# Similarity adds moved to VectorE, kept-row transposes placed behind the third half unit

## The edit

VectorE adds the kept rows to the sum of x and the transposes out of PSUM, into `sig2` in SBUF; the statistics, the gate's product and ScalarE's centring read x1 there. The gate's difference is centred, so that the margin can be taken from x1 without its mean removed. The first mixing stands earlier in TensorE's queue, with 33 instead of 37 warm-up matmuls. The down weights' low parts (`split_down`) are made by VectorE behind the ranking, not by GpSimd in between. `mixed_at` and `placed_at` set where, within segment b, TensorE transposes and counts batch b + 1: behind n = 0 and 1 in segment 0, and in segments 1 and 2 behind the third and fourth half unit (before: the first and second). The second layer norm's scale and the sort on GpSimd, and the centring on ScalarE, move with `placed_at`. Cut to its core:

```diff
-    WARM = (13, 6, 5, 3, 10)
+    WARM = (13, 10, 10)
...
+        def mixed_at(b):
+
+            return G * SEGMENTS[b][0] + (2 if b else 0) if b < B - 1 else None
+
+        def placed_at(b):
+
+            return mixed_at(b) + 1 if b < B - 1 else None
...
                 pe.wait_ge(kept_ready, t + 1)
                 for r in range(R):
-                    pe.matmul(mix_ps[:, r, :], ident[:, :], sig2[:, r, :], start=False, stop=False, skip_group_check=True)
-                for r in range(R):
                     for s in range(R):
                         mm = pe.matmul(mix_ps[:, r, P * s:P * (s + 1)], sig2[:, s, P * r:P * (r + 1)], ident[:, :],
                                        start=False, stop=True, skip_group_check=True)
...
                 for n in range(first, end + 2):
                     if n < end:
                         up(n, expert[n // G])
+                    if n == mixed_at(b):
+                        mix_kept(b + 1)
                     ahead = n // G + 1 if n % G == G - 1 and n // G + 1 in units else None
                     if ahead is not None:
                         transpose_x(ahead)
                     if first <= n - 1 < end:
                         transpose_h(n - 1)
+                    if n == placed_at(b):
+                        count_before(b + 1)
                     if n == end and drawn_early(b + 1):
                         transpose_x(units[-1] + 1)
                     if first <= n - 2:
@@ -413,11 +425,6 @@
                         subtract_x(units[-1] + 1)
                     if ahead is not None and not late(ahead) and not whole(ahead):
                         subtract_x(ahead)
-                    if b < B - 1:
-                        if n == first:
-                            mix_kept(b + 1)
-                        if n == first + 1:
-                            count_before(b + 1)
 
             pe.wait_ge(zeros_ready, 1)
             keep_warm(WARM[0])
@@ -425,18 +432,16 @@
             similarities(0)
             project(1)
             similarities(1)
+            pe.wait_ge(const_ready, 1)
+            mix_x(0)
             project(2)
             keep_warm(WARM[1])
+            mix_kept(0)
             similarities(2)
-            pe.wait_ge(const_ready, 1)
+            project(3)
+            count_before(0)
             keep_warm(WARM[2])
-            mix_x(0)
-            mix_kept(0)
-            keep_warm(WARM[3])
-            project(3)
-            keep_warm(WARM[4])
             similarities(3)
-            count_before(0)
             for i in range(PIECES):
                 pe.wait_ge(w_in[i], 32)
             pe.wait_ge(sim_copied, R * B)
...
             def centre(t):
                 act.wait_ge(mean_ready, t + 1)
                 for i in range(R * t, R * (t + 1)):
-                    ins = nc.scalar.activation(rows[:, i, XC:XC + D], mix_ps[:, i % R, :], ACT.Identity,
+                    ins = nc.scalar.activation(rows[:, i, XC:XC + D], sig2[:, i % R, :], ACT.Identity,
                                                bias=minus_mean[:, i:i + 1])
                     ins.then_inc(row_ready, 1)
+
+            def centre_gate():
+
+                act.wait_ge(gate_apart, 1)
+                nc.scalar.activation(gate_sb[:, 1, :], gate_sb[:, 0, :], ACT.Identity, scale=-0.5 / D,
+                                     accum_out=gate_mean[:, :]).then_inc(gate_meant, 1)
+                act.wait_ge(gate_meant, 1)
+                nc.scalar.activation(gate_diff[:, :], gate_sb[:, 0, :], ACT.Identity, scale=0.5,
+                                     bias=gate_mean[:, 0:1]).then_inc(gate_ready, 1)
 
...
                 for n in range(first, end + 2):
-                    if b < B - 1 and n == first + 1:
-                        centre(b + 1)
                     if n < end:
                         silu_of(n)
-                        if not late(n // G):
-                            u_of(n)
+                    if n == placed_at(b):
+                        centre(b + 1)
+                    if n < end and not late(n // G):
+                        u_of(n)
                     ahead = n // G + 1 if n % G == G - 1 and n // G + 1 in units else None
                     if ahead is not None:
                         x_hi(ahead)
@@ -628,9 +644,8 @@
                     if b == 0 and n == 1:
                         split_down(6)
                         split_down(7)
-                    if b < B - 2 and n == first + 2:
+                    if b < B - 2 and n == placed_at(b) + 1:
                         mix_ln1(b + 2)
-                    if b < B - 2 and n == first + 2:
                         sigmoid2(b + 2)
 
             copy_projections(0)
...
             def stats2(t):
+
                 dve.wait_ge(mixed_ready, t + 1)
                 for i in range(R * t, R * (t + 1)):
-                    n = step(nc.vector.bn_stats(stat2[:, i, :], mix_ps[:, i % R, :]))
+                    nc.vector.tensor_tensor(sig2[:, i % R, :], sig2[:, i % R, :], mix_ps[:, i % R, :],
+                                            ALU.add).then_inc(x1_added, 1)
+                for i in range(R * t, R * (t + 1)):
+                    dve.wait_ge(x1_added, i + 1)
+                    n = step(nc.vector.bn_stats(stat2[:, i, :], sig2[:, i % R, :]))
...
             def route(t):
                 if t == 0:
-                    dve.wait_ge(gate_diff_ready, 1)
+                    dve.wait_ge(gate_ready, 1)
                     dve.wait_ge(tokens_ready, 2)
                 for i in range(R * t, R * (t + 1)):
-                    dve.wait_ge(row_ready, i + 1)
                     if i:
                         dve.wait_ge(vector_step, steps[0])
                     step(nc.vector.scalar_tensor_tensor(
-                        out=gate_prod[:, :], in0=rows[:, i, XC:XC + D], scalar=1.0, in1=gate_diff[:, :],
+                        out=gate_prod[:, :], in0=sig2[:, i % R, :], scalar=1.0, in1=gate_diff[:, :],
                         op0=ALU.mult, op1=ALU.mult, accum_out=rows[:, i, MARGIN:MARGIN + 1]))
...
+            def split_down(i):
+                dve.wait_ge(d_hi_ready, i + 1)
+                nc.vector.tensor_tensor(d_lo[:, DP * i:DP * (i + 1)], d_raw[:, DP * i:DP * (i + 1)],
+                                        d_hi[:, DP * i:DP * (i + 1)].bitcast(F32), ALU.subtract).then_inc(d_lo_ready, 1)
+
...
-            ahead = (2, 3, 2, 0)
+            ahead = (1, 2, 2, 0)
             for t in range(B):
                 last = t == B - 1
                 keep_top(t)
                 for n in range(ahead[t]):
                     rank(t + 1, n)
                 stats2(t)
-                if not last:
-                    rank(t + 1, ahead[t])
                 placed = route(t)
                 destinations(t, placed)
-                for n in range(ahead[t] + 1, 0 if last else ROUNDS):
+                for n in range(ahead[t], 0 if last else ROUNDS):
                     rank(t + 1, n)
 
             units = SEGMENTS[-1]
             first, end = G * units[0], G * (units[-1] + 1)
+            for i in range(PIECES):
+                split_down(i)
             x_lo(units[0])
             for n in range(first, end + 2):
                 if n < end:
...
             split_gate_up(0)
             scale_of_x(0)
+            pool.wait_ge(gate_in, 16)
+            nc.gpsimd.tensor_tensor(gate_sb[:, 0, :], gate_sb[:, 0, :], gate_sb[:, 1, :], ALU.subtract).then_inc(gate_apart, 1)
             split_gate_up(1)
             split_gate_up(2)
 
             pool.wait_ge(kept_ready, 1)
             split_gate_up(3)
+            rstd_of_x1(0)
+            sort_rows(0)
+            scale_of_x(1)
             split_gate_up(4)
-            pool.wait_ge(gate_halved, 1)
-            nc.gpsimd.tensor_tensor(gate_diff[:, :], gate_sb[:, 0, :], gate_sb[:, 1, :],
-                                    ALU.subtract).then_inc(gate_diff_ready, 1)
-            rstd_of_x1(0)
-            scale_of_x(1)
-            sort_rows(0)
             split_gate_up(5)
+            scale_of_x(2)
+            pool.wait_ge(kept_ready, 2)
             split_gate_up(6)
-            split_gate_up(7)
-            pool.wait_ge(kept_ready, 2)
-            scale_of_x(2)
-            for i in range(3):
-                split_down(i)
 
             for b in range(B):
                 units = SEGMENTS[b]
                 first, end = G * units[0], G * (units[-1] + 1)
                 for n in range(first, end + 2):
-                    if b < B - 1 and n == first + 1:
+                    if n == placed_at(b):
                         rstd_of_x1(b + 1)
-                        if b == 0:
-                            scale_of_x(3)
-                            split_down(3)
                     if n < end and not late(n // G):
                         h_of(n)
-                    if b < B - 1 and n == first + 1:
+                    if n == placed_at(b):
                         sort_rows(b + 1)
+                        if b == 0:
```

(31 more changed lines are left out.)

## The program it belongs to

```python
sim  = einsum(Q, K) / (sqrt(d) * H)                       # Q = ctx Wq, K = ctx Wk
keep = sim >= top_k(sim, 76)[-1]
A    = sigmoid(sim) * keep
x1   = x + (1 - g) * layernorm(x) + g * 0.5 * (A + A.T)   # g = sigmoid(gamma_raw)
z    = layernorm(x1)
e, p = argmax(softmax(z @ gate_w.T)), max(softmax(...))
out  = x1 + p * ((silu(z @ w_gate[e].T) * (z @ w_up[e].T)) @ w_down[e].T)
```

## The kernel as it stood

| | before |
|---|---|
| time, median of 3 runs | 160.93 us (160.57 to 161.86) |
| profiled execution: its time, and the span of its trace | 160.89 us, span 159.1 us |
| busy PE (TensorE) | 130.5 us, 82% |
| busy DVE (VectorE) | 88.3 us, 55% |
| busy ACT (ScalarE) | 81.5 us, 51% |
| busy POOL (GpSimd) | 79.2 us, 50% |
| chain that ended last: PE, DVE, POOL | 63%, 13%, 10% |
| load of a sorted unit, issue to landing | 2.1 us |

### One profiled run, no edit

How to read it: one execution, slowest core, us unless ns; L and a number is a source line. 1 busy time by engine, 2 the same in 40 slices (tenths; PEclk the granted TensorE clock), 3 DMA queues, 4 the chain that set the end, 5 groups by cost and what they waited for, 6 DMA issues and landing times.

```text
span 159.1 us, 2469 instructions
## 1 busy us (share of the span) xinstructions
PE 130.5 (82%) x629; PEld 100.4 (63%) x629; DVE 88.3 (55%) x324; ACT 81.5 (51%) x178; POOL 79.2 (50%) x109
## 2 busy tenths in 40 slices
PE   7640999900899469798899999999999999999980
PEld 4410458500646257686787788787877888888870
DVE  0499993999995899619998005100114423253420
ACT  3186459995653724537495524825425544352410
POOL 6059839879899880594534675653440002011022
PEclk9955557995579955999999999999999999999999
DMA  3899992012000003010030010031121001001000
GB/s 75 272 340 394 397 402 106 2 36 70 2 0 0 2 33 100 0 37 0 33 89 12 33 37 0 4 115 52 37 59 43 0 0 37 0 0 36 0 2 33
DMA packets 6157, 11.50 MB, mean 72 GB/s; under 512 B 959, under 2 KB 3391, under 8 KB 6144
## 3 DMA queue, kind: packets, MB, share of 16 engines
q1 hardware_dynamic: 4960, 8.94, 16.7%
q0 software_dynamic: 816, 2.12, 3.8%
q10 hardware_dynamic: 368, 0.30, 0.6%
HBM read 9.10 MB, written 2.38 MB: 72 GB/s over the span
## 4 chain that ended last, share of the span: by engine, by line
PE 63%; DVE 13%; POOL 10%; issue 4%; DMA 4%; ACT 2%; SPq 1%; POOLq 1%; DVEq 0%; ACTq 0%
PE gu_ps L351 27%; PE y_ps L375 12%; PE y_ps L382 7%; PE ht_ps L361 5%; DVE left L709 4%; DMA d_raw<-w_down_dram 4%; DVE top L699 4%; PE gu_ps L279 3%; POOL d_lo L857 2%; PE mix_ps L291 2%; PE mix_ps L301 2%; PE mix_ps L298 2%; PE y_ps L253 2%; POOL gu_lo L851 2%; POOL h L900 2%
## 5 line engine op out<-in xcount | busy, mean ns | idle before, releaser
L913 POOL DMA_INDIRECT out_dram<-o,ux x9 | 8.9, 992 | 38.3 <-DVE o L797 34.3
L699 DVE MAX8 top<-left 128x8 f32<-128x256 f32 x72 | 26.5, 406 | 0.0
L709 DVE MATCH_REPLACE8 left<-top,left 128x256 f32<-128x256 f32 x64 | 25.5, 402 | 0.0
L851 POOL TENSOR_TENSOR gu_lo<-gu_raw,gu_hi 128x512 fp32r<-128x512 f32 x16 | 19.9, 1268 | 10.0 <-ACT gu_hi L514 6.9
L549 ACT ACTIVATE silu<-gu_ps,ux 128x512 f32<-128x512 f32 x18 | 12.4, 688 | 20.2 <-PE gu_ps L351 19.3
L351 PE MATMUL gu_ps<-gu_hi,xt_hi 128*128 x64 | 21.3, 413 | 0.6 <-issue 0.4
L375 PE MATMUL y_ps<-d_raw,ht_f 128*128 x80 | 21.1, 417 | 0.0
L351 PE MATMUL gu_ps<-gu_hi,xt_lo 128*128 x64 | 19.9, 393 | 0.0
L351 PE MATMUL gu_ps<-gu_lo,xt_hi 128*128 x64 | 19.9, 393 | 0.0
L780 DVE SCALAR_TENSOR_TENSOR h<-gu_ps,w2r,silu 128x512 f32<-128x512 f32 x8 | 6.0, 751 | 23.1 <-PE gu_ps L351 23.1
L900 POOL TENSOR_TENSOR h<-h,silu 128x512 f32<-128x512 f32 x10 | 12.7, 1271 | 11.2 <-ACT h L561 11.2
(11 more groups left out here) (120 smaller groups left out, 252.3 us busy)
## 6 DMA issues: line engine op xcount, KB each, us to landing
gu_raw<-w_gate_up_dram SPq DMA_DIRECT2D x8, 512.0 KB, 10.4
d_raw<-w_down_dram SPq DMA_DIRECT2D x8, 256.0 KB, 11.1
ux<-sorted_rows SPq DMA_DIRECT2D x9, 130.0 KB, 2.1
rows<-x_dram SPq DMA_DIRECT2D x1, 768.0 KB, 8.7
rows<-x_dram SPq DMA_DIRECT2D x1, 256.0 KB, 4.3
h<-gate_w_dram ACTq DMA_DIRECT2D x1, 256.0 KB, 6.3
ctx_sb<-ctx_t_dram SPq DMA_DIRECT2D x1, 192.0 KB, 6.4
out_dram<-o,ux POOLq DMA_INDIRECT x9, 2.4
```

The costliest lines, as they stand in the source:

```text
L699: ins = nc.vector.max(top8[:, n % 2, r, :], of)
L709: removed[r] = step(nc.vector.match_replace(left[:, r, :], top8[:, n % 2, r, :], of, LOWEST))
L851: ins = nc.gpsimd.tensor_tensor(gu_lo[:, at:at + half], gu_raw[:, at:at + half], gu_hi[:, at:at + half].bitcast(F32), ALU.subtract)
L913: nc.gpsimd.indirect_dma_start(out=out[:, :], out_offset=bass.IndirectOffsetOnAxis(ap=ux[:, u % NUX, ID:ID + 1].bitcast(U32), axis=0), in_ ...
```

## Measured

Change in run time: +10.1%.

The changed kernel took 176.49 us (median of 4 runs, 175.96 to 177.44) against 160.75 us before (median of 4 runs, 160.31 to 161.86): ratio 1.1011, 95% interval 1.0967 to 1.1055, so about 16 us slower. The profiled execution took 177.44 us, with a span of 175.7 us.

What follows compares the result with a forecast made beforehand. The prediction took a serial chain to bound the start and TensorE to bound the kernel from about 80 us on. It summed 160.9 - 8 + 13 to about 166 us, range 160 to 171 us.

Steps and rivals of the forecast that it cites:

- The stall at the next unit's transpose: Late counts of segments 2 and 3: about 3 us of TensorE work against nearly 8 us, so twice 5 us standing.
- The slower clock after the wait: TensorE's clock is slower after each of the two waits for sorted units: twice 1.5 us more.
- 13 us more: Loss from the late counts of segments 2 and 3: twice 5 us of standing and twice 1.5 us of slower clock.
- 8 us less: Gain from adds off TensorE, a shorter wait for h in segment 0 and earlier first mixing: together about 8 us.
- twelve adds: Of sixteen kept-row add matmuls taken off TensorE, the twelve in the segments: about 2.6 us at full clock.
- The wait for h in segment 0: TensorE's 3.4 us wait for h should mostly go, with part of the slow clock in the down product behind it.
- The earlier mixing: First mixing earlier in TensorE's queue: 2 to 3 us less of the 8.5 us wait for the first unit.

## Review

### Why the prediction was wrong

The direction was right, the size was not: 166 us was forecast, with a range to 171 us, and 176.49 us was measured.

**The main cause** is the placement of the kept-row transposes and counts of batches 2 and 3 behind the third and fourth half unit of segments 1 and 2, in place of the first and second: TensorE then runs out of work before the sorted rows have been through DRAM. With it alone put back, and all other parts of the change left in, the kernel took 156.43 us, 20 us less and 4 us less than before. With it alone put into the kernel before, that took 177.32 us in place of 160.52 us. In the changed kernel two waits for sorted units, 5.6 and 5.5 us, are the largest part; a wait of 4.4 us for h, which GpSimd finished late, is the next.

**The stall at the next unit's transpose: right, 1 us low for the two.** The prediction laid about 3 us of work of TensorE against nearly 8 us from the count to the landed unit, and so about 5 us of waiting in each of two segments. In the changed kernel 8.1 us passed, and the waits were 5.6 and 5.5 us. It also named what makes this dear: the queue is in order, with ready down products behind the transpose. With these two transposes of the changed kernel put back behind the down products the waits fell to 1.6 and 0.7 us, and the kernel took 166.87 us. The Trainium skill, "TensorE: Matmul & The Clock Gate", section "Step-by-step: what each phase is for", says that matmuls stay in program order; the trace agrees, as eight down products whose operands were ready began at 89.78 us, behind the transpose that stood waiting until 89.30 us.

**The slower clock after the wait: right in kind, a little low.** It was put at 1.5 us for each, although the example that it was taken from had 2.2 us for sixteen down products (5.83 us where 3.6 us would do). Eight down products took 3.41 us in place of 1.78 us, and sixteen took 5.56 us in place of 3.52 us (with the placement put back): 1.6 and 2.0 us.

**The step that failed, "13 us more": a term was missing.** The placement was to cost two waits of 5 us and two times 1.5 us for the clock. This sum had no effect of VectorE's eight subtractions of the down weights' low parts. They were put, in the diff, right behind the last sort position. The late count moved that point onto GpSimd's product for h, which took 5.84 us instead of 1.27 us. TensorE waited 4.4 us for it, and the scatter behind it started as much later. With the subtractions moved ahead of the last batch's statistics the kernel took 171.58 us and the long product was gone. With the placement put back the subtractions met GpSimd's work at another point, and no product for h took more than 1.47 us. Their cost is thus one of placement too. The terms from the trace are 5.6 + 5.5 + 4.4 us of waits, 1.6 + 2.0 us of slower down products and 0.6 us of a wait for ScalarE's mixed rows: 19.7 us, where the spans with the placement in and put back differ by 175.7 - 154.9 = 20.8 us. Of the nearly 8 us that the forecast of 13 us was short, 4.4 us are the missing wait for h.

The Trainium skill, "SBUF — State Buffer", section "Who interferes with whom", says that a VectorE instruction with two SBUF inputs contends with a GpSimd instruction that reads SBUF, and that whoever issues first holds the ports that the two share for the whole instruction. The trace agrees that they contend. As I read that rule, h would wait for the one subtraction under way when it was issued, at most 0.67 us by the trace (an estimate); here it was held for all eight.

**The step that failed on the other side, "8 us less" from the rest of the change: oversized.** With the placement put back it was worth about 4 us. The changed kernel transposed unit 1 at 61.33 us, before at 64.04 us: 2.7 us of gain, where the forecast had put some 6 of its 8 us ahead of this point (all but the eight of its twelve adds that stand behind it). The rest of the 4 us came behind it: from the transpose of unit 1 to the end the kernel with the placement put back needs 93.8 us, the kernel before 95.1 us. The wait for h in segment 0 did fall, from 3.4 to 1.7 us, and the down products behind it ran at full clock (3.6 us in place of 6.0 us). The earlier mixing was taken to be worth 2 to 3 us at unit 0; that unit was transposed at 39.40 us in place of 40.23 us, 0.8 us earlier (the wait there fell from 8.5 to 3.7 us, but mostly because TensorE had its other work in that time). And three things took part of the gain back: the unit was in SBUF at 39.4 us and ScalarE copied its transposes only at 43.7 us, behind weights and moments that now stood later in its queue, so the first up product began 1.8 us later than before; a new wait of 2.2 us for unit 1 stood behind the earlier down products; and ScalarE's first rounding of weights started at 10.4 us in place of 8.6 us. That last fits the gate's load, now issued among the first (10.4 to 11.0 us in the four traces that have it so, 8.6 and 9.9 us in the two without), but was not tried by itself.

### What to carry to other kernels

A step that feeds a transfer is to be placed by what the engine still has to do, and not only by what it then waits for: count the work left between the step and the first instruction that needs the transferred data, and lay it against the whole round trip. If it falls short, every ready instruction behind that consumer waits too, so either the step goes earlier or the consumer behind the ready work. And when a step moves, follow the long blocks that other engines run right behind it: they move onto something new.

### What the runs showed of the hardware

In the changed kernel one GpSimd product of two SBUF tensors that started 0.17 us into eight back-to-back VectorE subtractions of two SBUF tensors finished only after all eight, 5.84 us instead of 1.27 us; the same happened (5.84 us) with the two transposes put back behind the down products. But with the subtractions moved ahead of the last statistics, and with the placement put back, GpSimd got in between: its product took 1.47 to 1.69 us, and VectorE's eight took 7.1 and 6.9 us instead of 4.9 us. In the kernel before with the placement alone changed it was VectorE that was late: its two 128x1 steps for the places took 1.32 us beside a GpSimd product for h, and 0.35 us where none ran. What decides which of the two engines gives way is not shown by these traces.

TensorE's granted clock fell to its lower level, 1.2 GHz, in both long waits of the changed kernel (0.50 of full speed from 88 to 93 us and from 120 to 127 us, 1.00 in the same stretches with the placement put back), and the first matmuls after them paid for it: 3.41 us for eight down products in place of 1.78 us. These sizes are read in one execution, whose mean granted clock was 0.83; that of the other three executions of this kernel was 0.90 to 0.91.
